# Expert tiles add their gated rows to the output in DRAM by accumulating indirect transfers

**Profiler page.** One profiled execution on the slowest core, in us unless ns is written; L12 is line 12 of the kernel. 1 busy time (PEld: TensorE's weight loads), 2 busy tenths in 40 slices (PEclk: granted clock), 3 DMA queues, 4 the chain that ended last, 5 costly groups with the idle time before them and its releaser, 6 DMA issues.

```text
span 849.2 us, 9678 instructions
## 1 busy us (share of the span) xinstructions
PE 699.6 (82%) x2686; PEld 379.5 (45%) x2686; DVE 668.4 (79%) x750; ACT 496.1 (58%) x964; POOL 401.4 (47%) x278
## 2 busy tenths in 40 slices
PE   4828769989987998899799879978978763999990
PEld 2413224334443433444344444334334233999990
DVE  4389999999999999999989999998994542333335
ACT  4487657777687767777766677764442341333330
POOL 2034654567456545745664574556545023344441
PEclk9659979999999999999999999999999976999996
DMA  7244544345344543644454455335453204777756
GB/s 206 60 130 112 141 122 120 93 113 149 99 127 109 140 99 109 147 104 121 108 136 101 126 113 135 96 112 142 119 147 83 86 13 140 227 235 227 229 177 204
DMA packets 78708, 111.64 MB, mean 131 GB/s; under 512 B 8064, under 2 KB 31824, under 8 KB 78656
## 3 DMA queue, kind: packets, MB, share of 16 engines
q1 hardware_dynamic: 76128, 105.82, 46.4%
q0 software_dynamic: 2528, 5.20, 1.7%
HBM read 100.82 MB, written 10.18 MB: 131 GB/s over the span
## 4 chain that ended last, share of the span: by engine, by line
PE 34%; DVE 29%; ACT 18%; issue 8%; POOL 4%; DMA 3%; SPq 2%; DVEq 0%; POOLq 0%; ACTq 0%
DVE hs L1284 12%; ACT da L983 7%; PE bank L765 7%; DVE bx L1275 7%; PE bank L597 5%; PE bank L676 5%; PE bank L773 3%; PE bank L662 3%; POOL hc L456 3%; DVE a_or_experts L1163 2%; PE bank L586 2%; DVE prod_c L1199 2%; PE bank L670 2%; ACT tmp_c L848 1%; SPq L285 1%
## 5 line engine op out<-in xcount | busy, mean ns | idle before, releaser
L456 POOL TENSOR_TENSOR hc<-hs,bcs 128x1024 f32<-128x1024 f32 x128 | 301.4, 2355 | 280.0 <-DVE bx L1275 260.2
L1284 DVE TENSOR_TENSOR_SCAN hs<-da,bx 128x1024 f32<-128x1024 f32 x128 | 292.4, 2284 | 3.5
L676 PE MATMUL bank<-hc,ident 128*128 128x512 f32 x512 | 250.6, 619 | 36.1 <-POOL hc L456 35.9
L676 PEld LDWEIGHTS bank<-hc,ident 128*128 128x128 f32 x512 | 95.7, 195 | 169.7 <-issue 107.4
L983 ACT ACTIVATE da<-dt,neg_a 128x510 f32<-128x510 f32 x256 | 163.1, 708 | 8.8 <-DVE dt L1180 4.6
L1275 DVE TENSOR_TENSOR bx<-keep,bcs 128x1024 f32<-128x1024 f32 x128 | 157.7, 1232 | 6.4 <-DVE hs L1284 0.5
L1390 DVE TENSOR_TENSOR da<-da,bank 128x512 f32<-128x512 f32 x39 | 26.8, 687 | 76.7 <-PE bank L765 76.7
L939 ACT ACTIVATE act_c<-bank 128x512 f32<-128x512 f32 x64 | 38.1, 596 | 80.0 <-PE bank L597 79.9
L765 PE MATMUL bank<-hs,a_or_experts 128*128 128x128 f32 x624 | 77.5, 278 | 0.0
L765 PEld LDWEIGHTS bank<-hs,a_or_experts 128*128 128x128 f32 x624 | 74.4, 195 | 0.0
L466 POOL DMA_INDIRECT xs_rows<-h_tok,slot x32 | 39.3, 1227 | 68.3 <-DVE slot L1250 45.7
(11 more groups left out here) (204 smaller groups left out, 895.3 us busy)
## 6 DMA issues: line engine op xcount, KB each, us to landing
bcs<-bc_rows SPq DMA_DIRECT2D x128, 512.0 KB, 4.8
a_or_experts<-in_L_ffn_W SPq DMA_DIRECT2D x86, 256.0 KB, 4.2
hs<-xs_rows SPq DMA_DIRECT2D x39, 64.5 KB
x_all<-in_L_attn_hidden_states SPq DMA_DIRECT2D x8, 256.0 KB, 5.3
keep<-ys_rows SPq DMA_DIRECT2D x8, 256.0 KB, 5.0
out<-x_all SPq DMA_DIRECT2D x8, 256.0 KB, 3.6
sh_rows<-sh_stage SPq DMA_DIRECT2D x7, 256.0 KB, 5.3
keep<-sh_rows SPq DMA_DIRECT2D x7, 256.0 KB, 3.7
```

The source lines that it names most:

```text
L456: pool.tensor_tensor(hc[:, n % RING_P], hs[:, n % RING_H], bcs[:, n % RING_C, 1].unsqueeze(1).broadcast_to([P, H, GT]), ALU.mult)\
L676: last = mm(Y[h][:, :], ident[:, :], hc[:, n % RING_P, h, :], start=False, stop=(n == NS - 1))
L1284: dve.tensor_tensor_scan(hs[:, n % RING_H].rearrange("p h t -> p (h t)"), da[:, n % RING_A].rearrange("p h b t -> p (h b t)"), bx[:, :], 0 ...
```

**Old kernel.**

| what | before |
|---|---|
| median of 3 runs | 847.64 us |
| the profiled execution's own time | 850.98 us |
| its span | 849.2 us |
| granted TensorE clock, mean | 0.938 |
| TensorE matmul, VectorE, ScalarE, GpSimd busy | 82%, 79%, 58%, 47% |
| one indirect store of a tile on GpSimd (L505), 39 of them | 976 ns |
| bytes moved by DMA | 111.64 MB |

**Task.**

```python
mod = (_silu(L0_c) @ L0_wmod).reshape(16, 6, 1, -1)
sa, ca, ga, sb, cb, gb = (mod[:, i] for i in range(6))      # gates ga, gb floored to |g| >= 0.25
h = _layernorm(x) * (1 + ca) + sa
x = x + ga * mamba_block(h)
h = _layernorm(x) * (1 + cb) + sb                           # (16, 256, 128)
shared = geglu(h, w1s, w2s, w3s)
idx = argmax(h @ Wg)                                        # one of 8 experts per token
for e in range(8):
    y = geglu(h, W1[e], W2[e], W3[e])                       # gelu(h@W1) * (h@W2) @ W3, inner width 512
    final = final + where(idx == e, y, 0)
return x + gb * (shared + final)
```

**Modification.** The row that travels with a token becomes 257 floats: the normalised row, the gate row of its sequence, the number. ScalarE writes the gate rows into `h2_tok` for each group. When the base (`x` plus gated shared part) of a group is ready, it is stored to the output. VectorE's copy out of the down projection becomes a multiplication by the tile's gate rows, and GpSimd's indirect store goes to the output itself with an add in the transfer; rows with a number of 4,096 or more (blank ones) are dropped by a bounds check. `ys_rows`, the eight loads, sixteen VectorE operations and eight stores at the end are gone. The ring of tile rows has eight buffers and is freed by `yo`. Two small tiles of the setup move into `act_c`.

```diff
@@ -36,8 +36,9 @@
 XP = R + 2 * NS
 REG = B * S + P
 SPARE = NE * REG
+ROW = 2 * D + 1
 TILES = (B * S + NE * (P - 1)) // P
-U = 4
+U = 8
 EPS_LN, EPS_RMS = 1e-5, 1e-6
 
 RING_A, RING_H, RING_C, RING_P = 4, 4, 4, 4
@@ -85,7 +86,7 @@
 
             "e_dve", "tail_idx", "tails_out", "tables", *(f"xt_in{r}" for r in range(U)), "xt_read", "ext", "up1_ps", "up2_ps",
             "gelu_done", "prod_done", "down_ps", *(f"w12_in{r}" for r in range(4)), "yo", "numbered", "row_idx", "ys_out0", "ys_out1",
-            *(f"gathered{j}" for j in range(G)), "weighted", "final_sum", "out_done",
+            "base_out",
         )
         s = {n: ctx.enter_context(nc.semaphore(n)) for n in names}
 
@@ -110,7 +111,7 @@
         ln_in, ln_moe = sb("ln_in", [P, 1]), sb("ln_moe", [P, 1])
         row_scale = sb("row_scale", [XP, 1])
         eps_ln, eps_rms, one = sb("eps_ln", [P, 1]), sb("eps_rms", [P, 1]), sb("one", [P, 1])
-        c_sb, c_silu, c_t = sb("c_sb", [B, D]), sb("c_silu_sb", [B, D]), sb("c_t", [P, B])
+        c_t = sb("c_t", [P, B])
         gate16 = sb("gate16", [B, D])
 
 
@@ -156,12 +157,13 @@
         yt, tmp_c, sh_stage = sb("yt", [P, H, GT]), sb("tmp_c", [P, GT]), sb("sh_stage", [P, GT])
         hid, rms_c = yt[:, 0, :], yt[:, 1, :]
         act_c = sb("act_c", [P, 2, GT])
+        c_sb, c_silu = act_c[0:B, 0, 0:D], act_c[0:B, 0, D:2 * D]
         gate_t1, gate_t2, gate_t3 = (hid[0:B, k * D:(k + 1) * D] for k in range(3))
         mod_t1, mod_t2 = tmp_c[:, 0:B], tmp_c[:, B:2 * B]
         prod_c = sb("prod_c", [P, FC, GT])
         wmod = prod_c[:, :, :].rearrange("p c t -> p (c t)")[:, 0:6 * D]
         n2 = tmp_c[:, :].rearrange("p (t d) -> p t d", t=TG)
-        h2_t, h2_tok = sb("h2_t", [P, GT]), sb("h2_tok", [P, TG, D + 1])
+        h2_t, h2_tok = sb("h2_t", [P, GT]), sb("h2_tok", [P, TG, ROW])
         stats_c, mv_c, rstd_c = sb("stats_c", [P, TG, 6]), sb("mv_c", [P, 3, TG]), sb("rstd_c", [P, TG])
         lmax, eq, rev = sb("lmax", [P, TG]), sb("eq", [P, TG, NE]), sb("rev", [P, NE])
         emax, onehot = sb("emax", [P, TG]), sb("onehot", [P, TG, NE], BF16)
@@ -183,13 +185,13 @@
         number, row_idx = sb("number", [P, TILES]), sb("row_idx", [P, 2], U32)
 
 
-        blank = hc[:, :, :, :].rearrange("p r h t -> p (r h t)")[:, 0:NE * (D + 1)].rearrange("p (e d) -> p e d", e=NE)
+        blank = hc[:, :, :, :].rearrange("p r h t -> p (r h t)")[:, 0:NE * ROW].rearrange("p (e d) -> p e d", e=NE)
 
 
         ring = hs[:, :, :, :].rearrange("p r h t -> p (r h t)")
         ext = ring[:, 0:2 * P].rearrange("p (r d) -> p r d", r=2)
         yo = ring[:, 2 * P:4 * P].rearrange("p (r d) -> p r d", r=2)
-        xt = ring[:, 4 * P:4 * P + U * (D + 1)].rearrange("p (r d) -> p r d", r=U)
+        xt = ring[:, 4 * P:4 * P + U * ROW].rearrange("p (r d) -> p r d", r=U)
         ring2 = da[:, :, :, :, :].rearrange("p r h b t -> p (r h b t)")
         gel = ring2[:, 0:2 * FF].rearrange("p (r f) -> p r f", r=2)
         pe_ = ring2[:, 2 * FF:4 * FF].rearrange("p (r f) -> p r f", r=2)
@@ -200,8 +202,8 @@
         Y, AW, CW = bank[2:4], bank[4:6], bank[6:8]
 
 
-        xs_rows = nc.dram_tensor("xs_rows", (SPARE + NE * P, D + 1), F32, kind="Internal").ap()
-        ys_rows = nc.dram_tensor("ys_rows", (NUMBERS * P, D), F32, kind="Internal").ap()
+        xs_rows = nc.dram_tensor("xs_rows", (SPARE + NE * P, ROW), F32, kind="Internal").ap()
+        out_rows = out.rearrange("b s d -> (b s) d")
 
 
         sh_rows = nc.dram_tensor("sh_rows", (G, P, GT), F32, kind="Internal").ap()
@@ -359,6 +361,15 @@
             for j in range(G - 1):
                 load(y_rows[:, j * TG:(j + 1) * TG, :].rearrange("p t d -> p (t d)"), sh_rows[j], "sh_in")
 
+            out_v = out.rearrange("b (t p) d -> p (b t) d", p=P)
+
+            def base_out(j):
+                sp.wait_ge(s["base_ready"], j + 1)
+                load(out_v[:, j * TG:(j + 1) * TG, :], x_all[:, j * TG:(j + 1) * TG, :], "base_out")
+
+            for j in range(G - 1):
+                base_out(j)
+
             def load_w12(k):
                 e = sp.value_load(exp_tab[0:1, k:k + 1], min_val=0, max_val=NE - 1)
                 positive(sp, s["up2_ps"], k - RING_W + 1)
@@ -369,13 +380,14 @@
             sp.wait_ge(s["tables"], 1)
             for k in range(RING_W):
                 load_w12(k)
+            base_out(G - 1)
             sp.wait_ge(s["scattered"], 16 * NT)
             sp.wait_ge(s["tails_out"], 16 * NE)
             sp.wait_ge(s["zeros_out"], 16)
 
             def load_tile(k):
                 row = sp.value_load(row_tab[0:1, k:k + 1], min_val=0, max_val=SPARE + (NE - 1) * P)
-                positive(sp, s["xt_read"], k - U + 1)
+                positive(sp, s["yo"], k - U + 1)
                 positive(sp, s["numbered"], k - U + 1)
                 sp.dma_start(xt[:, k % U, :], xs_rows[bass.ds(row, P), :]).then_inc(s[f"xt_in{k % U}"], 16)
 
@@ -386,17 +398,6 @@
 
             for r in range(2):
                 sp.wait_ge(s[f"ys_out{r}"], 16 * ((TILES + 1 - r) // 2))
-            sp.wait_ge(s["base_ready"], G)
-            y_v = ys_rows[0:NT * P, :].rearrange("(t p) d -> p t d", p=P)
-            for j in range(G):
-                load(y_rows[:, j * TG:(j + 1) * TG, :], y_v[:, j * TG:(j + 1) * TG, :], f"gathered{j}")
-
-            out_v = out.rearrange("b (t p) d -> p (b t) d", p=P)
-            for j in range(G):
-                sp.wait_ge(s["final_sum"], j + 1)
-                sp.dma_start(out_v[:, j * TG:(j + 1) * TG, :], x_all[:, j * TG:(j + 1) * TG, :]).then_inc(s["out_done"], 16)
-            sp.wait_ge(s["out_done"], 16 * G)
-
 
 
         @block.gpsimd
@@ -432,7 +433,7 @@
             setup(pool.tensor_copy(pid[:, :], iota_i[:, 0:1]))
             setup(pool.tensor_scalar(iota_k[:, :], iota_j[:, :], float(P), None, ALU.mult))
             setup(pool.tensor_scalar(token[:, :], iota_k[:, :], pid[:, :], None, ALU.add))
-            setup(pool.tensor_copy(blank[:, :, D], token[:, NT + NE:NUMBERS]))
+            setup(pool.tensor_copy(blank[:, :, ROW - 1], token[:, NT + NE:NUMBERS]))
             setup(pool.tensor_scalar(region[:, :], iota_j[:, 0:NE], float(REG), None, ALU.mult))
             setup(pool.tensor_copy(base[:, :], region[:, :]))
             setup(pool.tensor_scalar(rev[:, :], iota_j[:, 0:NE], -1.0, float(NE), ALU.mult, ALU.add))
@@ -482,7 +483,7 @@
             pool.wait_ge(s["nsum_done"], G * NS)
             pool.memset(blank, 0.0).then_inc(s["pool_setup"], 1)
             pool.wait_ge(s["pool_setup"], POOL_SETUP + 1)
-            pool.tensor_copy(blank[:, :, D], token[:, NT:NT + NE]).then_inc(s["pool_setup"], 1)
+            pool.tensor_copy(blank[:, :, ROW - 1], token[:, NT:NT + NE]).then_inc(s["pool_setup"], 1)
             pool.wait_ge(s["pool_setup"], POOL_SETUP + 2)
             c_scatter(G - 1)
 
@@ -502,9 +503,11 @@
                 apart(pool)
                 pool.wait_ge(s["row_idx"], k + 1)
                 pool.wait_ge(s["yo"], k + 1)
-                pool.indirect_dma_start(out=ys_rows, out_offset=bass.IndirectOffsetOnAxis(ap=row_idx[:, b:b + 1], axis=0),
-                                        in_=yo[:, b, :], in_offset=None).then_inc(s[f"ys_out{b}"], 16)
-
+                pool.indirect_dma_start(out=out_rows, out_offset=bass.IndirectOffsetOnAxis(ap=row_idx[:, b:b + 1], axis=0),
+                                        in_=yo[:, b, :], in_offset=None, bounds_check=B * S - 1, oob_is_err=False,
+                                        compute_op=ALU.add).then_inc(s[f"ys_out{b}"], 16)
+
+            pool.wait_ge(s["base_out"], 16 * G)
             for k in range(TILES):
                 store(k)
 
@@ -966,6 +969,8 @@
             def c_h2tok(j):
                 filled(act, "c", C_FREED, C_BACK, j)
                 positive(act, s["scattered"], 16 * TG * j)
+                f(h2_tok[:, :, D:2 * D].rearrange("p (b t) d -> p b t d", b=GB),
+                  gate_b[:, GB * j:GB * (j + 1), :].unsqueeze(2).broadcast_to([P, GB, TG // GB, D]), ACT.Copy)
                 f(h2_tok[:, :, 0:D], CW[1][:, :].rearrange("p (t d) -> p t d", t=TG), ACT.Copy).then_inc(s["c_h2tok"], 1)
 
             def sh_copy(j):
@@ -1064,7 +1069,7 @@
                 act.wait_ge(s["xt_read"], k + 1)
                 positive(act, s["up2_ps"], k - 1)
                 f(ext[:, k % 2, :], bank[0][:, 0:P], ACT.Copy).then_inc(s["ext"], 1)
-                f(number[:, k:k + 1], xt[:, k % U, D:D + 1], ACT.Copy).then_inc(s["numbered"], 1)
+                f(number[:, k:k + 1], xt[:, k % U, ROW - 1:ROW], ACT.Copy).then_inc(s["numbered"], 1)
 
             def e_gelu(k):
                 act.wait_ge(s["up1_ps"], k + 1)
@@ -1246,7 +1251,7 @@
                 link_c(dve.tensor_tensor(rk[:, :, :], rk[:, :, :], onehot[:, :, :], ALU.mult))
                 link_c(dve.tensor_reduce(slot_f[:, :], rk[:, :, :], AX, ALU.add))
                 positive(dve, s["scattered"], 16 * TG * j)
```

(12 more changed lines are left out.)

**Forecast.** TensorE was taken to bound the expert stage, one tile per 2.78 us, with a serial tail behind it. Span 849.2 - 16.3 + 2 = about 835 us, so 834.5 us was predicted, range 830 to 852.

**Outcome.** New time over old: 1.0064, so slower.

The changed kernel took 857.06 us (median of 15 runs, 849.02 to 860.72) against 851.63 us for the kernel before beside it (15 runs, 846.62 to 859.62): a ratio of 1.0064, 95% interval 1.0034 to 1.0095. It is slower by 0.6%, about 5.4 us; the forecast was 13 us faster.

The account below looks back on a forecast made before the run.

Parts of the forecast that it names:

- The change takes that whole tail off the path: After the last expert store: gathering, gating, adding and storing leave the end of the span, saving 16.3 us.
- The eight base stores ... I charge nothing for them: During router and shared FFN of the last group: base stores use nearly idle DMA engines, charged nothing.
- A few more stalls that TensorE does not feel: Expert stage: slower accumulating stores cause some extra waits, but TensorE keeps starting a tile every 2.78 us.
- one turn of the ring: Two yo buffers, expert stage: copy 0.29, issue delay 0.79, landing 2.25, together 3.3 us against 5.57 for two tiles.
- The accumulate must read the output before it writes: Last store's landing of 2.25 us: reading the output first adds an estimated 1 to 2 us.
- The strongest way to the other side: Expert stage: accumulating store needs 6 us, ring 7.1, tile 3.55; 39 tiles lose 30, about 865 us; slower by over 1%: 0.16.
- Scattered rows twice as long ... about 0.5 us; an extra ScalarE copy per group, hidden: Before the first expert tile: wider scattered rows add about 0.5 us; ScalarE's added copy in each group costs nothing.

**Why the prediction was wrong.**

The main cause of the outcome, in one sentence: the change took 9.2 us off the end where 16.3 were forecast, and paid 8.5 us of it back in the expert stage, where two output buffers are too few for a store that lands 4.8 us after its issue, and 4.9 us more in front of the stage, which the copy of the gate rows explains in part. The profiled span came out 18.5 us above the forecast sum of 834.9 us: 8.5 in the stage, 5.6 at the end and 4.4 in front (counting 0.5 of the 2 us that the sum added as in front). With four buffers instead of two and nothing else changed, the kernel went from 1.0064 to 0.9964 of the time before, and its stage from 122.3 to 113.6 us.

- **"The change takes that whole tail off the path", 16.3 us: the term was too large.** With only the gather, the sums and the stores removed from the kernel before, the span fell by 10.7 us (849.2 to 838.5) and the time to 0.9886. A closing drain of GpSimd ends 6.53 us after its last indirect store instruction; it had been hidden behind the work that was removed. In the changed kernel all data had landed at 847.8 and the program ended at 853.4. The closing drains of the other engines took between 7 ns (SyncE) and 0.8 us (TensorE) in the same traces, GpSimd's 7.7 and 8.3 us.
- **"The eight base stores ... I charge nothing for them": right.** With the end removed and the eight stores of the base added, the first tile's transpose started 1.0 us later, the stage was no longer than before (112.9 against 113.8 us).
- **"A few more stalls that TensorE does not feel": the step that failed and cost most.** The sum set one turn of the ring at 3.3 us against 5.57 us for two tiles, with the landing of the quiet last store, 2.25 us. Between weight loads a plain store landed after 3.1 us (median, the end removed alone) and the accumulating one after 4.8. With 4.8 the turn is 0.29 us for the multiplication, 0.87 until GpSimd starts the store (746.31 to 747.18) and 4.8 until it lands, 6.0 us in all. That is more than two tiles take, so VectorE waited 39.6 us and the stage took 122.3 / 39 = 3.14 us a tile. In the trace of before VectorE already waited for a store 3 times, up to 0.9 us; with a turn of 3.3 us it would not have waited at all, so the quiet landing was the wrong row to use.
- **"The accumulate must read the output before it writes", 1 to 2 us: right in size under load (3.1 to 4.8 us), but charged once at the end instead of 39 times in the ring.** At the quiet end, where the sum had it, the last store was through 2.7 us after its issue (845.09 to 847.8) against 2.25. With the add removed from the changed kernel's store, GpSimd's instruction was 0.98 us again instead of 1.56 and the stage 114.2 us. An accumulating tile makes some four times the packets of a plain one (3,744 against 921 in 80 us) and holds the DMA engines three times as long (19.2% against 6.5%).
- **The strongest way to the other side** (an accumulating store that needs 6 us, a ring that turns in 7.1, about 865 us) named this mechanism. The mechanism came true; its size did not, since landings were 4.8 us in the median and reached 6 only at times. The result, 0.6% slower, is within 1% of before, for which the prediction had a chance of 0.14; slower by over 1%, with 0.16, did not come about.
- **"Scattered rows twice as long ... about 0.5 us; an extra ScalarE copy per group, hidden": wrong.** With rows of 129 floats, no copy of the gates and the accumulate kept, the first transpose came at 716.48 instead of 720.77. The copy stands in front of a gelu that VectorE needs: 0.52 us in each of six groups, gone from five of them when the copy was made for the first group only. That kernel was 0.7% faster than the changed one, though its own trace started the stage no earlier (721.08). The rest of the late start is not explained: the three traces of kernels with 129 floats a row start the stage at 715.92 to 716.88, the five with 257 at 717.25 to 723.51, and the earliest of these has the same work in front of the stage as the changed kernel.
- What stays open: with narrow rows the accumulating stage was 115.9 us, with wide rows in DRAM of which only the narrow part was loaded it was 121.3. The bytes loaded per tile are therefore not the reason, and which property of the wide rows slows it was not found.

**What to carry to other kernels.**

When work at the end is removed, look at what ran hidden beside it: the closing instructions of every engine belong to the list, and a kernel whose last act is an indirect DMA from GpSimd ends later than that DMA lands (by 5.4 to 5.6 us here). Before a store is made costlier, work out the turn of its buffers (copy, delay to issue, landing under the load of that stage) against the time of as many tiles as there are buffers; where the sum is near, add a buffer along with the change, since here that alone was worth 1.0%. An added operation on an engine that is 58% busy is not hidden if the next thing that engine does is what the critical engine waits for.

**What the hardware showed that was not expected.**

- GpSimd's closing drain ended 6.53 to 6.54 us after the end of its last indirect DMA instruction in all eight traces, with plain and accumulating stores alike.
- An indirect store of 128 rows of 512 bytes took GpSimd 0.98 us plain and 1.56 us with the add; a bounds check that dropped rows added nothing that can be seen (978 against 976 ns). The Trainium skill, DMA: Bandwidth & Descriptors, section "SWDGE vs HWDGE vs iDMA", says that accumulating in a transfer is for GpSimd's software queue only, so the dearer instruction can't be moved to SyncE; no run here tried.
- Indirect stores landed 3.1 us after their issue plain (the kernel before without its end) and 4.4 to 4.8 us accumulating, medians under the load of the weights and of the stores whose landing the traces tell.
- DMA engines 97% busy did not slow the stage (113.6 us with four output buffers), while 91% with two went with 122.3.
